# Graph convolutions of a four-layer graph network by chunks of nodes, with one-hot products in place of scatters

## The chip, the cores and the metric

The kernel runs on one core of a Trainium2 chip. The metric is the device time of one execution in microseconds (us); lower is better. The median of three runs of the kernel before is 9909.4 us (9895.91 to 9911.9).

## The reference

A graph of 100000 nodes with 128 float32 features and 50000 edges, sorted by destination. Four layers stand one behind the other, each of the form x = x + layer(normalised x): two graph convolutions (one layer, "L0"), attention over edges with a feed-forward part (L1), attention over edges (L2), and gated messages over edges (L3). The change concerns the two graph convolutions above all. Cut to them:

```python
def _gcn_layer(x, src, dst, norm, W, b):
    h = x @ W
    msg = h[src] * norm[:, None]
    out = jax.ops.segment_sum(msg, dst, num_segments=x.shape[0])
    return out + b
# src, dst are the 50000 edges and one loop per node; norm = dis[src] * dis[dst], dis = rsqrt(degree)
h = jax.nn.relu(_gcn_layer(x, src, dst, norm, W1, b1))
h = jax.nn.relu(_gcn_layer(h, src, dst, norm, W2, b2))
```

The kernel uses that the sum over edges and the product with W can change places: it sums rows of a table (features times dis) over the edges of each node, adds the node's own row, and then multiplies by W, by dis of the node, and adds the bias.

## The kernel before

Nodes are handled in 98 chunks of 1024 (128 partitions times 8 rows of 128 features, 512 KB), edges in 98 blocks of 512 (4 lanes of 128). The program is a chain of stages; each ends with a barrier of all engines (`phase`, L96). `walk` (L65) writes each engine's order inside a stage: a list of steps with a lag each, so that at time t a step with lag l handles item t - l, in six buffers.

Stages in order: constants; `degrees` (L294: in-degrees by one-hot products, and the flag `in_time`, which says that node chunks never run ahead of their edge blocks by over one block); `norm_nodes` (L414: layer norm, relu, times dis; SP writes each result twice, into the table L436 and into the accumulator of sums L437); graph convolution 1 and 2 (`gcn_layer`, L664); attention layer 1 (L1132); feed-forward (L1357); its addition (L1464); attention layer 2 (L1532); messages over edges (L1784); output (L1962).

A graph convolution does the following for each block of edges. SP loads the block's node numbers (L710) and a copy of its destinations on all partitions (L514). POOL gathers 4 times 128 source rows with indirect DMAs (L611). DVE builds `same`, a 0/1 matrix of which edges of the block have equal destinations (L529). PE multiplies the gathered rows by it (L577, 10 products of 128x128), so that each edge holds the sum of all that share its destination. ACT copies the sums (L589), and POOL adds them with 4 indirect DMAs into the accumulator in DRAM (L604); edges that are not the first of their destination go to spare rows. Where they go is worked out by `merge_place` (L540 to L555) in graph convolution 1 and kept in `dst_targets`; convolution 2 and both attention layers read it back with `merge_recall` (L563).

```python
walk(pool, n_blocks, [(0, fetch), (1, add)])
...
pass_over(pe, [(0, merge)], [(1, multiply), (0, turn_over)])
```

Beside the edges, 7 blocks behind, run the chunks of nodes: SP loads the accumulator (L727) once the scatters of the blocks concerned have landed, PE transposes it (L808, 8 transposes), ACT copies it (L831), PE multiplies by W (L818, 8 products), DVE scales and adds the bias (L779), ACT rectifies and scales (L841, convolution 1) or DVE adds the layer's input (L789, convolution 2), and SP stores the result (L734; in convolution 1 twice, into the next table and the next accumulator). Convolution 2 also has SP write zeros to the accumulator of attention layer 1 (L644).

A float32 product is two MATMUL instructions in the trace, a transpose is one. In the trace the numbers in names are left out: both convolutions are `gcn_together`, both attention layers `l_together`, `x` is any of x1 to x3.

## Time and profile before

| what | value |
|---|---|
| median of three runs | 9909.4 us |
| span of the profiled execution (its own time is given as this span alone) | 9901.2 us |
| PE, DVE, ACT, POOL busy | 65%, 54%, 46%, 60% of the span |
| matmuls, DVE, ACT, POOL instructions | 33125, 19346, 10009, 4715 |
| moved by DMA | 1810 MB, mean 183 GB/s |
| the two graph convolutions | from 643 to 3306 us of the span |

Busy time is the share of the span in which an engine had an instruction; register and semaphore work and the issue of DMAs by SP don't count. The granted clock is a share of TensorE's full 2.4 GHz; 0.50 is its lower level, 1.2 GHz, and a value between is a mix of the two over the stretch. The DMA share is the mean busy share of 16 DMA engines.

### The profile page before, as it was taken

Reading aid. Unit: us, or ns where it says so; the run is one execution under the profiler, and the core shown is the slowest. Engines: PE = TensorE matmul, PEld = TensorE weight load, DVE = VectorE, ACT = ScalarE, POOL = GpSimd, SP = SyncE. Lnnn points to the kernel's source line nnn. Section 1 sums busy time; section 2 is a strip of 40 time slices with the busy share of each in tenths; the row PEclk is TensorE's granted clock in tenths of the full one; section 3 lists DMA queues with packets and bytes.
Section 4 is the critical chain, followed back from the end, with each engine's and each line's share of the span. In section 5 each row is a group of like instructions: output and inputs, shape, how many; then the busy total and the mean of one; then the engine's idle time right before and its main releaser. Section 6 shows DMA issues by size and latency. Waiting matters only on the chain. (4 is left out here: it accounts for less than half of the span.)

```text
span 9901.2 us, 133476 instructions
## 1 busy us (share of the span) xinstructions
PE 6442.6 (65%) x33125; PEld 4915.7 (50%) x33125; DVE 5342.3 (54%) x19346; ACT 4528.1 (46%) x10009; POOL 5918.8 (60%) x4715
## 2 busy tenths in 40 slices
PE   6015555445455466777679974589999996666656
PEld 2015554444454455555554433466666664545456
DVE  8644444323333466666666642366666645555568
ACT  1852332311111266666653332356666655444479
POOL 0038888677777678777740000477777747888810
PEclk9557777767777788888889985678888877777789
DMA  1977777777778566666655569666666654444479
GB/s 46 373 252 175 182 187 181 197 199 218 221 212 219 163 167 179 175 179 181 173 151 153 153 217 359 196 172 177 176 181 181 177 154 79 71 71 71 68 269 361
DMA packets 958258, 1810.38 MB, mean 183 GB/s; under 512 B 216771, under 2 KB 467843, under 8 KB 957830
## 3 DMA queue, kind: packets, MB, share of 16 engines
q1 hardware_dynamic: 587910, 1495.60, 43.9%
q0 software_dynamic: 370048, 311.79, 21.3%
q14 instruction: 235, 1.93, 0.1%
q8 instruction: 65, 1.06, 0.0%
HBM read 999.45 MB, written 807.37 MB: 182 GB/s over the span
## 5 line engine op out<-in xcount | busy, mean ns | idle before, releaser
L611 POOL DMA_INDIRECT l_together_rows<-x,l_together_end x1568 | 1566.8, 999 | 1698.8 <-DMA l_together_end<-in_ends 1188.3
L577 PE MATMUL gcn_together_merge_psum<-gcn_together_rows,gcn_together_same 128*128 128x128 f32 x3920 | 774.1, 382 | 1715.2 <-DMA gcn_together_rows<-gcn_table,gcn_together_end 1709.3
L577 PEld LDWEIGHTS gcn_together_merge_psum<-gcn_together_rows,gcn_together_same 128*128 128x128 f32 x3920 | 731.2, 289 | 1757.8 <-issue 1079.8
L604 POOL DMA_INDIRECT gcn_sum<-gcn_together_sums,gcn_together_target x784 | 1261.6, 1609 | 290.2 <-issue 228.9
L604 POOL DMA_INDIRECT l_sum<-l_together_sums,l_together_target x784 | 1254.5, 1600 | 281.5 <-issue 240.3
L611 POOL DMA_INDIRECT gcn_together_rows<-gcn_table,gcn_together_end x784 | 798.5, 1018 | 911.0 <-DMA gcn_together_end<-in_ends 673.0
L779 DVE SCALAR_TENSOR_TENSOR gcn_together_y<-gcn_together_product,const_dis,const_rows 128x128 f32<-128x128 f32 x1568 | 423.3, 343 | 1410.5 <-PE gcn_together_product L818 786.7
L589 ACT ACTIVATE gcn_together_sums<-gcn_together_merge_psum 128x512 f32<-128x512 f32 x196 | 117.0, 597 | 1868.1 <-PE gcn_together_merge_psum L577 1204.6
L972 PE MATMUL l_together_kv<-const_matrices,l_together_edge_normed_T 128*128 128x256 f32 x1568 | 650.7, 544 | 423.0 <-DVE l_together_message L949 421.4
L146 DVE BATCH_NORM_STATS2 l_together_edge_ln_stats<-l_together_rows 128x6 f32<-128x128 f32 x1568 | 322.0, 278 | 998.2 <-DMA l_together_rows<-x,l_together_end 998.2
L604 POOL DMA_INDIRECT l_sum<-l_edges_sums,l_edges_target x392 | 646.1, 1648 | 133.6 <-issue 117.0
L208 ACT ACTIVATE l_together_edge_normed<-l_together_rows,l_together_edge_ln_shift,l_together_edge_ln_scale 128x128 f32<-128x128 f32 x1568 | 622.5, 484 | 1.1 <-DVE l_together_edge_ln_shift L200 1.1
L972 PEld LDWEIGHTS l_together_kv<-const_matrices,l_together_edge_normed_T 128*128 128x128 f32 x1568 | 354.0, 255 | 540.5 <-issue 371.5
L577 PE MATMUL l_together_merge_psum<-l_together_message,l_together_same 128*128 128x136 f32 x3920 | 524.7, 293 | 0.0
L611 POOL DMA_INDIRECT l_edges_rows<-x,l_edges_end x392 | 388.2, 990 | 217.9 <-issue 121.6
L577 PEld LDWEIGHTS l_together_merge_psum<-l_together_message,l_together_same 128*128 128x128 f32 x3920 | 507.3, 203 | 0.0
L1456 ACT ACTIVATE ffn_hidden<-ffn_up,const_columns 128x512 f32<-128x512 f32 x392 | 248.0, 684 | 428.5 <-PE ffn_up L1432 428.5
L818 PE MATMUL gcn_together_product<-const_matrices,gcn_together_acc_T 128*128 128x128 f32 x3136 | 425.2, 294 | 22.8 <-DVE gcn_together_y L779 20.6
L818 PEld LDWEIGHTS gcn_together_product<-const_matrices,gcn_together_acc_T 128*128 128x128 f32 x3136 | 416.5, 214 | 25.9 <-ACT gcn_together_acc_T L831 23.1
L1680 PE MATMUL l_together_product<-const_matrices,l_together_normed_T 128*128 128x128 f32 x1568 | 424.4, 356 | 0.0
L577 PE MATMUL l_edges_merge_psum<-l_edges_message,l_edges_same 128*128 128x128 f32 x1960 | 383.2, 382 | 11.7 <-ACT l_edges_sums L589 11.7
L577 PEld LDWEIGHTS l_edges_merge_psum<-l_edges_message,l_edges_same 128*128 128x128 f32 x1960 | 381.5, 300 | 12.9 <-issue 12.7
(225 smaller groups left out, 15507.9 us busy)
## 6 DMA issues: line engine op xcount, KB each, us to landing
l_together_acc<-l_sum SPq DMA_DIRECT2D x196, 544.0 KB, 6.0
gcn_together_acc<-gcn_sum SPq DMA_DIRECT2D x196, 512.0 KB, 6.0
l_together_xs<-x SPq DMA_DIRECT2D x196, 512.0 KB, 5.1
l_sum<-gcn_together_zeros SPq DMA_DIRECT2D x197, 272.0 KB, 4.9
l_sum<-l_together_zeros SPq DMA_DIRECT2D x197, 272.0 KB
norm_nodes_xs<-in_x SPq DMA_DIRECT2D x98, 512.0 KB, 5.8
gcn_table<-norm_nodes_out SPq DMA_DIRECT2D x98, 512.0 KB, 4.1
gcn_sum<-norm_nodes_out SPq DMA_DIRECT2D x98, 512.0 KB, 5.0
```

Source lines behind the costliest of these rows:

```text
L146: last = nc.vector.bn_stats(st["stats"][:, s, r, :], x[:, r, :])
L208: last = nc.scalar.activation(out[:, r, :], x[:, r, :], ACT.Relu, bias=st["shift"][:, s, r:r + 1], scale=st["scale"][:, s, r:r + 1])
L577: last = nc.tensor.matmul(st["psum"][:, to // 2, at:at + st["width"]], st["same"][:, s % 2, lane, to * P:(to + 1) * P], message(lane), sta ...
L589: nc.scalar.activation(st["sums"][:, s % 2, :, :].rearrange("p (b l) w -> p b (l w)", b=2), st["psum"][:, :, 0:2 * st["width"]], ACT.Copy) ...
L604: pool.indirect_dma_start(accumulator, bass.IndirectOffsetOnAxis(ap=st["target"][:, s, lane:lane + 1], axis=0), st["sums"][:, s % 2, lane, ...
L611: pool.indirect_dma_start(rows[:, lane, :], None, table, bass.IndirectOffsetOnAxis(ap=numbers[:, lane:lane + 1], axis=0)).then_inc(done, 16)
L779: last = nc.vector.scalar_tensor_tensor(out=y[:, r, :], in0=banks(product[:, :, :])[:, r, :], scalar=k["dis"][:, bass.ds(n * ROWS + r, 1)] ...
L818: last = nc.tensor.matmul(banks(product[:, :, :])[:, r, :], acc_T[:, r, :], weight, start=True, stop=True)
L972: nc.tensor.matmul(kv, st["normed_T"][:, lane, :], w_kv, start=bias is None, stop=True)
L1456: last = nc.scalar.activation(hidden[:, s % 2, f, :], up[s % 2][:, f, :], ACT.Relu, bias=k["col"][b])
L1680: last = nc.tensor.matmul(product[:, r * D:(r + 1) * D], normed_T[:, s % 2, h * LANES + r, :], k["W"]["l3_c"], start=False, stop=True)
```

## The change

The two graph convolutions no longer scatter. A new stage, `chunk_tables`, runs once ahead of `norm_nodes`: it writes the edges (source, destination, weight) to DRAM in order, works out at which edge each chunk of 1024 nodes begins, loads for each chunk the 640 edges from there on (98 small DMAs, each with an address read into a register, half on SP's queue and half on ACT's), transposes them on PE into tables of 128 partitions by 98 chunks by 5 tiles (`ends`, `near`, `weights`), and checks that all edges with a real destination are inside the windows below; the flag `in_time` is lowered if not. `weights` and the second half of `ends` are filled but read nowhere else.

`windows` gives for each of a chunk's 5 tiles of 128 edges the range of nodes that it may reach; for these inputs the ranges are 0 to 360, 152 to 656, 368 to 944, 592 to 1024 and 816 to 1024, 2080 nodes wide together.

In `gcn_chunks` POOL gathers 5 tiles per chunk. SP loads the chunk's rows of the table. PE adds, in PSUM, 8 products of the chunk's rows by the identity (which transposes them) and 10 products of gathered rows by one-hot matrices (5 tiles, two halves each). DVE makes the one-hot matrices with 5 comparisons. After that the chain is as before: ACT's copy, PE's product with W, DVE's scale and bias, ACT's or DVE's last step, one store.

`norm_nodes` and convolution 1 each store once instead of twice. Attention layer 1 now works out `dst_targets` with `merge_place`, since no scatter came before it. The branch on `in_time` covers the convolutions and attention layer 1 together; its other side is the old `gcn_layer` with `begin_sums` ahead.

```diff
+TILES = 5
+ROOM = TILES * P
+MARGIN = 4.4
+HOTS = 3
+def windows(n_nodes, n_edges):
+    each = n_nodes / n_edges
+    out = []
+    for i in range(TILES):
+        low = max(0, P * i * each - MARGIN * each * math.sqrt(P * i))
+        high = min(CHUNK, P * (i + 1) * each + MARGIN * each * math.sqrt(P * (i + 1)))
+        out.append((int(low) // ROWS * ROWS, -(-int(high) // ROWS) * ROWS))
...
+def chunk_tables(nc, k, dst_rows, src_rows, edge_weight, listed, n_blocks, n_chunks, n_nodes, reach):
+    n_pad = n_chunks * CHUNK
+    assert n_blocks <= P and n_chunks <= P
+    with phase(nc, "tables") as (sbuf, psum, sem):
...
+            def load_own(eng, chunks):
+                for c in chunks:
+                    at = eng.value_load(starts[0:1, c:c + 1], min_val=0, max_val=n_blocks * BLOCK)
+                    eng.dma_start(own[c:c + 1, :, :].rearrange("c e a -> c (e a)"),
+                                  listed[bass.ds(at, ROOM), :].rearrange("e a -> (e a)").unsqueeze(0)).then_inc(own_in, 16)
...
+                sp.wait_ge(kept, 32)
+                sp.wait_ge(starts_ready, 1)
+                load_own(sp, range(0, n_chunks, 2))
...
+                sp.dma_start(given[:, 0, :], src_rows).then_inc(given_in, 16)
+                sp.dma_start(given[:, 1, :], dst_rows).then_inc(given_in, 16)
+                sp.dma_start(given_weight[:, :], edge_weight.rearrange("b p l -> b (p l)")).then_inc(given_in, 16)
...
+                sp.dma_start(listed[0:n_blocks * BLOCK, :].rearrange("(b e) a -> b (e a)", e=BLOCK),
+                             in_order[:, :, :].rearrange("b e a -> b (e a)")).then_inc(kept, 16)
...
+                for a in range(4):
+                    for i in range(TILES):
+                        tile = own[:, i * P:(i + 1) * P, a] if a < 3 else own_near[:, i * P:(i + 1) * P]
+                        last = nc.tensor.transpose(turned[a][:, i * n_chunks:(i + 1) * n_chunks], tile, k["identity"][0:n_chunks, 0:n_chunks])
...
-def norm_nodes(nc, k, x, table, accumulator, n_chunks):
+def norm_nodes(nc, k, x, table, n_chunks):
...
-                    sp.dma_start(chunk_of(accumulator, n), flat(out[:, s, :, :])).then_inc(stored[s], 16)
...
+def begin_sums(nc, table, accumulator, n_chunks):
...
+def reach_mark(st, nc, dve, k, summed, n, s):
+    if reused(n, HOTS):
+        dve.wait_ge(summed, n - HOTS + 1)
+    for i, (a, b) in enumerate(st["reach"]):
+        last = nc.vector.tensor_scalar(reach_of(st, i, s % HOTS), k["node_numbers"][:, :, a:b],
+                                       k["near"][:, bass.ds(n, 1), i:i + 1].rearrange("p c i -> p (c i)"), None, ALU.is_equal)
+    last.then_inc(st["hot_ready"], 1)
+def ends_copy(nc, act, k, end, fetched, ready, n, s, width):
+    if reused(n, SLOTS):
+        act.wait_ge(fetched, n - SLOTS + 1)
+    nc.scalar.activation(end[:, s, 0:width], k["ends"][:, bass.ds(n, 1), 0:width].rearrange("p c w -> p (c w)"), ACT.Copy).then_inc(ready, 1)
+def gcn_chunks(nc, k, name, reach, table, zero_next, weight, bias, x, outs, n_chunks):
+    with phase(nc, name) as (sbuf, psum, sem):
+        end = sbuf("end", [P, SLOTS, TILES], I32)
+        rows = sbuf("rows", [P, SLOTS, TILES, D])
+        tab = sbuf("tab", [P, SLOTS, ROWS, D])
+        xs = sbuf("xs", [P, SLOTS, ROWS, D]) if x is not None else None
+        hot = reach_state(sbuf, sem, reach)
+        sum_T = sbuf("sum_T", [P, 2, ROWS, P])
+        y = sbuf("y", [P, 2, ROWS, D])
+        result = sbuf("result", [P, SLOTS, ROWS, D])
+        sums = [psum(f"sums{u}", [P, 2, 512]) for u in range(2)]
+        product = [psum(f"product{u}", [P, 2, 512]) for u in range(2)]
...
+                def load(n, s, turn):
+                    if reused(n, SLOTS):
+                        sp.wait_ge(summed, n - SLOTS + 1)
+                    sp.dma_start(flat(tab[:, s, :, :]), chunk_of(table, n)).then_inc(tab_in[s], 16)
+                    if x is not None:
+                        if reused(n, SLOTS):
+                            sp.wait_ge(finished, n - SLOTS + 1)
+                        sp.dma_start(flat(xs[:, s, :, :]), chunk_of(x, n)).then_inc(x_in[s], 16)
+                def clear(n, s, turn):
+                    if zero["acc"] is not None:
+                        each = zero["part"] // n_chunks
+                        zero_step(zero, sp, n * each, each)
+                def store(n, s, turn):
+                    sp.wait_ge(finished, n + 1)
+                    for out in outs:
+                        sp.dma_start(chunk_of(out, n), flat(result[:, s, :, :])).then_inc(stored[s], 16)
+                walk(sp, n_chunks, [(4, store), (0, load), (0, clear)])
+                zero_end(zero, sp)
+                for s in range(SLOTS):
+                    sp.wait_ge(stored[s], 16 * stores * uses(n_chunks, s))
+                def fetch(n, s, turn):
+                    if reused(n, SLOTS):
+                        pool.wait_ge(summed, n - SLOTS + 1)
+                    pool.wait_ge(end_ready, n + 1)
+                    pool.sem_inc(passed)
+                    gather(pool, rows[:, s, :, :], table, end[:, s, :], TILES, gathered[s])
+                walk(pool, n_chunks, [(0, fetch)])
...
+                def add_bias(n, s, turn):
+                    dve.wait_ge(multiplied, n + 1)
+                    if reused(n, 2):
+                        dve.wait_ge(finished, n - 1)
+                    for r in range(ROWS):
+                        last = nc.vector.scalar_tensor_tensor(out=y[:, s % 2, r, :], in0=banks(product[s % 2][:, :, :])[:, r, :],
+                                                              scalar=k["dis"][:, bass.ds(n * ROWS + r, 1)], in1=bias,
+                                                              op0=ALU.mult, op1=ALU.add)
+                    last.then_inc(biased, 1)
+                def add_own(n, s, turn):
+                    dve.wait_ge(biased, n + 1)
+                    dve.wait_ge(x_in[s], (turn + 1) * 16)
+                    if reused(n, SLOTS):
+                        dve.wait_ge(stored[s], turn * 16 * stores)
+                    nc.vector.scalar_tensor_tensor(out=flat(result[:, s, :, :]), in0=flat(y[:, s % 2, :, :]), scalar=0.0,
+                                                   in1=flat(xs[:, s, :, :]), op0=ALU.max, op1=ALU.add).then_inc(finished, 1)
+                walk(dve, n_chunks, [(0, lambda n, s, turn: reach_mark(hot, nc, dve, k, summed, n, s)), (2, add_bias)]
+                     + ([(2, add_own)] if x is not None else []))
+                def total(n, s, turn):
+                    pe.wait_ge(tab_in[s], (turn + 1) * 16)
+                    if reused(n, 2):
+                        pe.wait_ge(copied, n - 1)
+                    for r in range(ROWS):
+                        nc.tensor.matmul(banks(sums[s % 2][:, :, :])[:, r, :], tab[:, s, r, :], k["identity"][:, :],
+                                         start=r % LANES == 0, stop=False)
+                    pe.wait_ge(hot["hot_ready"], n + 1)
+                    pe.wait_ge(gathered[s], (turn + 1) * TILES * 16)
+                    for i, (a, b) in enumerate(hot["reach"]):
+                        for h in range(2):
+                            last = nc.tensor.matmul(sums[s % 2][:, h, :].rearrange("p (r q) -> p r q", q=P)[:, :, a:b], rows[:, s, i, :],
+                                                    reach_of(hot, i, s % HOTS)[:, h * LANES:(h + 1) * LANES, :],
+                                                    start=False, stop=i == TILES - 1)
+                    last.then_inc(summed, 1)
+                def multiply(n, s, turn):
+                    pe.wait_ge(copied, n + 1)
+                    if reused(n, 2):
+                        pe.wait_ge(biased, n - 1)
+                    for r in range(ROWS):
+                        last = nc.tensor.matmul(banks(product[s % 2][:, :, :])[:, r, :], sum_T[:, s % 2, r, :], weight, start=True, stop=True)
+                    last.then_inc(multiplied, 1)
+                walk(pe, n_chunks, [(0, total), (1, multiply)])
...
+                def copy(n, s, turn):
+                    act.wait_ge(summed, n + 1)
+                    if reused(n, 2):
+                        act.wait_ge(multiplied, n - 1)
+                    nc.scalar.activation(flat(sum_T[:, s % 2, :, :]), sums[s % 2][:, :, :].rearrange("p b w -> p (b w)"),
+                                         ACT.Copy).then_inc(copied, 1)
+                def rectify(n, s, turn):
+                    act.wait_ge(biased, n + 1)
+                    if reused(n, SLOTS):
+                        act.wait_ge(stored[s], turn * 16 * stores)
+                    for r in range(ROWS):
+                        last = nc.scalar.activation(result[:, s, r, :], y[:, s % 2, r, :], ACT.Relu,
+                                                    scale=k["dis"][:, bass.ds(n * ROWS + r, 1)])
+                    last.then_inc(finished, 1)
+                walk(act, n_chunks, [(0, lambda n, s, turn: ends_copy(nc, act, k, end, summed, end_ready, n, s, TILES)),
+                                     (3, copy)] + ([(4, rectify)] if x is None else []))
...
-def attend_compare(st, nc, dve, k, n, s, turn):
+def attend_compare(st, nc, dve, k, n, s, turn, places_known):
     dve.wait_ge(st["ends_in"][s], (turn + 1) * 16 * st["end_loads"])
     merge_compare(st["mg"], nc, dve, st["end"][:, s, LANES:], n, s, turn)
-    merge_recall(st["mg"], nc, dve, k["dst_targets"], n, s)
+    if places_known:
+        merge_recall(st["mg"], nc, dve, k["dst_targets"], n, s)
+    else:
+        merge_place(st["mg"], nc, dve, k, n, s, k["dst_targets"])
...
-                                (3, lambda n, s, turn: attend_compare(ed, nc, dve, k, n, s, turn)),
+                                (3, lambda n, s, turn: attend_compare(ed, nc, dve, k, n, s, turn, False)),
...
+        reach = windows(n_nodes, n_blocks * BLOCK)
+        chunk_tables(nc, k, dst_rows, src_rows, edge_weight, listed, n_blocks, n_chunks, n_nodes, reach)
+        norm_nodes(nc, k, x, gcn_table1, n_chunks)
+        def layers(together):
+            if together:
+                gcn_chunks(nc, k, "gcn1", reach, gcn_table1, None, k["W"]["gcn_w1"], k["row"]["gcn_b1"], None, (gcn_table2,), n_chunks)
+                gcn_chunks(nc, k, "gcn2", reach, gcn_table2, l1_sum, k["W"]["gcn_w2"], k["row"]["gcn_b2"], x, (x1,), n_chunks)
+            else:
+                begin_sums(nc, gcn_table1, gcn_sum1, n_chunks)
+                gcn_layer(nc, k, "gcn1_apart", ends, dst_rows, gcn_table1, gcn_sum1, None, k["W"]["gcn_w1"], k["row"]["gcn_b1"],
+                          None, (gcn_table2, gcn_sum2), n_blocks, n_chunks, False, False)
+                gcn_layer(nc, k, "gcn2_apart", ends, dst_rows, gcn_table2, gcn_sum2, l1_sum, k["W"]["gcn_w2"], k["row"]["gcn_b2"],
+                          x, (x1,), n_blocks, n_chunks, False, True)
...
```

## Rows read from the trace of the kernel before

**Rows 1.** The page's granted clock, in 40 slices of the span.

```profile
PEclk9557777767777788888889985678888877777789
```

**Rows 2.** Busy time by stage; columns: length, five engines, clock, DMA share, GB/s.

```profile
core 0: us, PE busy (x) PEld busy (x) DVE busy (x) ACT busy (x) POOL busy (x), PEclk, DMA share, GB/s
218.00:643.00 425.00, 0.00 (x0) 0.00 (x0) 252.30 (x1471) 352.62 (x981) 0.00 (x0) 0.50 0.98 363
643.00:1953.00 1310.00, 670.18 (x4312) 647.13 (x4312) 574.90 (x2451) 381.88 (x980) 1022.56 (x784) 0.75 0.71 177
1953.00:3306.00 1353.00, 668.25 (x4312) 645.49 (x4312) 481.46 (x1471) 159.56 (x197) 1037.56 (x784) 0.75 0.77 212
3306.00:5166.00 1860.00, 1257.69 (x7056) 1037.56 (x7056) 1147.09 (x4712) 1135.85 (x2845) 1420.06 (x1176) 0.85 0.63 171
5166.00:5860.00 694.00, 675.36 (x1568) 298.62 (x1568) 415.92 (x789) 249.79 (x395) 0.00 (x0) 0.99 0.50 150
6292.00:8120.00 1828.00, 1664.91 (x8111) 1140.30 (x8112) 1105.98 (x4403) 1100.69 (x2800) 1401.22 (x1176) 0.81 0.63 170
```

**Rows 3.** Who waited for whom, first graph convolution (700 to 1900 us): total, times, longest.

```profile
PE gcn_together_merge_psum L577 <- DMA gcn_together_rows<-gcn_table,gcn_together_end: 572.3, 92, 11.6
...
POOL gcn_sum L604 <- issue: 113.7, 373, 0.4
POOL gcn_together_rows L611 <- issue: 106.7, 350, 0.3
```

**Rows 4.** Groups by line and tile: busy us, mean ns | idle before, releasers.

```profile
L604 POOL DMA_INDIRECT gcn_sum<-gcn_together_sums,gcn_together_target x784 | 1261.6, 1609 | 290.2 <-issue 228.9
L611 POOL DMA_INDIRECT gcn_together_rows<-gcn_table,gcn_together_end x784 | 798.5, 1018 | 911.0 <-DMA gcn_together_end<-in_ends 673.0
...
L529 DVE TENSOR_SCALAR gcn_together_same<-gcn_together_key_rows,gcn_together_key 128x512 f32<-128x512 int32 x196 | 96.6, 493 | 0.0
L529 DVE TENSOR_SCALAR gcn_together_same<-gcn_together_key_rows,gcn_together_key 128x128 f32<-128x128 int32 x196 | 59.1, 302 | 133.3 <-PE gcn_together_merge_psum L577 124.4
L789 DVE SCALAR_TENSOR_TENSOR gcn_together_result<-gcn_together_y,gcn_together_xs 128x1024 f32<-128x1024 f32 x98 | 120.2, 1227 | 6.2
```

**Rows 5.** Timeline in the first graph convolution: start us, duration us, instructions merged.

```profile
1309.02 4.60 PE L577 MATMUL gcn_together_merge_psum<-gcn_together_rows,gcn_together_same 128*128 128x128 f32 x20 [11.08 <-DMA gcn_together_rows<-gcn_table,gcn_together_end]
...
1318.75 2.47 PE L577 MATMUL gcn_together_merge_psum<-gcn_together_rows,gcn_together_same 128*128 128x128 f32 x20 [1.65 <-DMA gcn_together_rows<-gcn_table,gcn_together_end]
...
1321.05 1.95 PE L818 MATMUL gcn_together_product<-const_matrices,gcn_together_acc_T 128*128 128x128 f32 x16
...
1321.84 2.43 ACT L841 ACTIVATE gcn_together_result<-gcn_together_y,const_dis 128x128 f32<-128x128 f32 x8
...
1324.18 1.00 ACT L831 ACTIVATE gcn_together_acc_T<-gcn_together_turned 128x1024 f32<-128x1024 f32 x1
1324.48 2.16 DVE L779 SCALAR_TENSOR_TENSOR gcn_together_y<-gcn_together_product,const_dis,const_rows 128x128 f32<-128x128 f32 x8 [1.22 <-ACT gcn_together_result L841]
```

**Rows 6.** Busy time of 6 us with few transfers but gathers, second attention layer.

```profile
6306.00:6312.00 6.00, 0.00 (x0) 0.00 (x0) 2.46 (x14) 3.22 (x10) 4.64 (x5) 0.50 0.21 55
```

**Rows 7.** Timeline: last transfer of one stage, first of the next, three times.

```profile
637.73 0.43 SPq L437 DMA_DIRECT2D gcn_sum<-norm_nodes_out  x1
643.21 0.34 SPq L710 DMA_DIRECT2D gcn_together_end<-in_ends  x1
...
1947.58 0.43 SPq L734 DMA_DIRECT2D gcn_sum<-gcn_together_result  x1
...
1953.00 0.34 SPq L710 DMA_DIRECT2D gcn_together_end<-in_ends  x1
...
3297.55 0.43 SPq L644 DMA_DIRECT2D l_sum<-gcn_together_zeros  x1
...
3306.33 0.35 SPq L885 DMA_DIRECT2D l_together_end<-in_ends  x1
```

**Rows 8.** Timeline of norm_nodes: one chunk's eight activations, and the next chunk's.

```profile
225.17 3.19 ACT L482 ACTIVATE norm_nodes_out<-norm_nodes_xs,norm_nodes_ln_shift,norm_nodes_scale 128x128 f32<-128x128 f32 x8 [0.44 <-DVE norm_nodes_ln_shift L460]
...
229.22 3.18 ACT L482 ACTIVATE norm_nodes_out<-norm_nodes_xs,norm_nodes_ln_shift,norm_nodes_scale 128x128 f32<-128x128 f32 x8 [0.44 <-DVE norm_nodes_ln_shift L460]
```

**Rows 9.** Place finding in one block: its first and last instruction of 11.

```profile
1302.31 0.29 DVE L540 CUSTOM_DVE_ANT_0 gcn_together_masked<-gcn_together_same,const_earlier 128x128 f16<-128x128 f32 x1
...
1304.57 0.17 DVE L554 TENSOR_TENSOR const_dst_targets<-gcn_together_step,gcn_together_key 128x4 f32 x1 [0.25 <-DVE gcn_together_step L546]
```

**Rows 10.** DVE's longest wait in the first attention layer (3450 to 5050 us).

```profile
DVE l_together_edge_ln_stats L146 <- DMA l_together_rows<-x,l_together_end: 489.7, 81, 9.8
```

190 lines of the change are left out of this document (168 added, 22 removed).

## Prediction

> **What bounds the kernel now.** The page's line of the granted clock [rows 1] shows 7 to 8 tenths from the third slice on, full speed only at the start and in the feed-forward stage; so the windows by stage come next [rows 2]. The two convolutions take 1310 and 1353 us, 2663 together, and are the only stages that the change rebuilds. In both PE and DVE are about half busy or less and the DMA share is 0.71 and 0.77, so none of these is full. POOL is: its 784 instructions are busy for 1022.6 us in convolution 1, and the waits say that it stands 0.30 us before each with nothing to wait for (113.7 / 373 and 106.7 / 350) [rows 3]. 1022.6 + 784 x 0.30 = 1258 of 1310 us. By block: four gathers at 1.018 + 0.30 and four scatters at 1.609 + 0.30 make 5.3 + 7.6 = 12.9 of the 13.4 us that a block takes [rows 4]. PE waits 572 us of 1200 for gathered rows [rows 3]: gather n+1 is queued on POOL ahead of scatter n, and the scatter needs the sums of n, so the rows come no earlier. The convolutions are bound by POOL, and the scatters are three fifths of it.
>
> **Outside the convolutions** the span holds 9901.2 - 2663 = 7238.2 us. The sum is made against this profiled execution; the median of the timed runs is 8.2 us above its span, and I add 8 at the end.
>
> **POOL after.** Per chunk five gathers, no scatter: 5 x 1.32 = 6.6 us. The scatters go altogether. What is late next has to be looked for.
>
> **PE after, per chunk, at full clock.** In float32 a product of 128 columns is two instructions. Twenty of them run in 2.47 us at the upper level and 4.60 us at the lower one, 16 products with W in 1.95 [rows 5]: 0.125 us per instruction. Wide ones come from the feed-forward stage: 1568 instructions of 512 columns in 675.4 us at clock 0.99 [rows 2], 0.431 us each, or 0.84 ns per column. The 8 products by the identity and the 8 by W are 32 instructions: 4.0 us. They replace 8 transposes (one instruction each) and the 8 by W. The one-hot products cover 2 x 1040 columns, 180, 252, 288, 216 and 104 per half: 4 x 1040 x 0.84 ns = 3.5 us, and 0.15 more because the narrowest costs the 0.125 floor. Sum 7.63, with 0.12 for the three hand-overs 7.75 us. That is more than POOL's 6.6, so PE becomes the bound, at 7.75 in place of 13.4 us.
>
> **The others per chunk.** DVE: an int32 comparison of 512 columns takes 493 ns and of 128 columns 302 [rows 4], 0.50 ns per column and some 0.15 us fixed when they follow closely; the five one-hot comparisons of 2080 columns cost about 1.75 us. With scale and bias 2.16 [rows 5] and, in convolution 2, the own rows 1.23 [rows 4] it is 5.1 us. ACT: copy 1.0, rectify 2.43 [rows 5], a small copy of ends 0.2: 3.7 us. Both are under 7.75. The waits added do not close a loop either: gathers of chunk n start once ACT has copied chunk n-4 and have about three periods to land; the marks for chunk n+1 are made in the period before PE needs them, with some 4 us to spare; SP, which has loads queued behind the store of chunk n-4, issues the table's rows over one period ahead. DMA: `norm_nodes` moves 363 GB/s at share 0.98 [rows 2], 1.42 us per 512 KB. A gather costs 0.25 us of all 16 engines (6 us x 0.21 for five) [rows 6]. Convolution 1: load, store, five gathers: 2.9 + 1.3 = 4.2 us. Convolution 2: two loads, one store and 544 KB of zeros, 2.13 MB: 5.9 + 1.3 = 7.2 us. At a period of 7.75 that would be share 0.93, far above the 0.77 that this mix had [rows 2]. Bounds for the period of convolution 2 are 7.6 (hidden wholly) and 10.5 (its 7.2 at a share of 0.69, nearer to the share before); I take 8.3, share 0.87, since loads here are issued ahead and no scatter stands between them.
>
> **Clock.** Both convolutions ran at a granted 0.75 [rows 2], a mix of 1.2 and 2.4 GHz: the first 20 products after 11.1 us of idle PE were at the lower level (4.60), the next 20 after 1.65 us of idle at the upper one [rows 5]. The feed-forward stage, busy for 675 of 694 us, had 0.99 [rows 2]. A PE that is the bound should look like that; 7.63 us counts it near 1.
>
> A rule bears on this. The Trainium skill, "TensorE: Matmul & The Clock Gate", Part 4, says that transposes in transpose mode do not count as activity for the clock; the change takes eight per chunk away. By it the clock would rise even where PE is not full, but the sum is the same.
>
> **Convolutions.** Start and end of a stage: 5.4 us between the last transfer of one stage and the first of the next [rows 7], 6.6 for the first gathers, about 8 for the last chunk's copy, product, bias and rectify, and landings; I take 25. Convolution 1: 98 x 7.75 + 25 = 785. Convolution 2: 98 x 8.3 + 25 = 838. Together 1623 for 2663.
>
> **chunk_tables.** New and alone on the path. Loads, casts and the ordered store: about 10 us (602 KB out, landings as in the gap of rows 7). Then 49 times on each of two queues an address read and a DMA. A DMA issue takes 0.43 us [rows 7]. No row shows a read by itself. Stage changes with one (5.48 and 8.78 us from issue to issue, the first and third of rows 7) against one without (5.42) put it between 0 and 3.4 us; nothing suggests that the wider gap is all its doing, as it also waits for zeros to land. I take 1.1, so 49 x 1.5 = 75 us. Tail: 20 small transposes, casts and sums, a barrier: 20. Sum 105; ends 45 and 225.
>
> **norm_nodes.** The second store goes, which takes DMA from 4.3 to 2.9 us per chunk. But two chunks' activations start 4.05 us apart with the queues still empty [rows 8]: the chain ACT, DVE, ACT is next. 98 x 4.05 + 12 = 409 of 425: -15. Ends -25 and 0.
>
> **Attention layer 1.** `merge_place` in place of the recall: 2.4 us of DVE per block (1302.31 to 1304.74) less 0.15 for the cast [rows 9]. POOL hides it: 1420 + 1176 x 0.30 = 1773 of 1860 us [rows 2], and DVE itself waits 490 of 1600 us for gathered rows, 5 us a block [rows 10]. Targets are made two blocks ahead of the scatter. If that cover were gone it would cost 98 x 2.2 = 216. I take +10; ends 0 and 216. Constants, `degrees` and one branch less: +1.
>
> **Sum.** 7238 + 1623 + 105 - 15 + 10 + 1 = 8962, as a timed median 8970 us.
>
> **Rivals.**
> Clock stays mixed (0.12). For it: attention layer 2 has PE busy for 1665 of 1828 us and still only 0.81 [rows 2]. Against: it mixes in 3-row bf16 products, which this loop has not. At 0.75 a chunk takes 7.63 / 0.75 + 0.1 = 10.3, both convolutions 2069, total 9416.
> Transfers bind convolution 2 (0.11): at 10.5 us a chunk 1054 in place of 838, total 9186.
> POOL is held up by DVE (0.10). A gather takes 1018 ns on average here, and four comparisons a block already ran beside it; they are of the fast kind, 0.50 ns per column where the sum of two tensors takes 1227 ns for 1024 [rows 4]. If instead each of the new comparisons stopped POOL for its whole length, POOL would take 6.6 + 1.75 = 8.35 us: 196 x 8.35 + 50 = 1687, total 9034. The Trainium skill, "SBUF — State Buffer", "Who interferes with whom", states such a lock: a comparison of this kind takes the port pair that GpSimd needs to write descriptors. The average above speaks for a mild form at most.
> Address reads at their upper end (0.08): 9090. Placing not hidden in attention layer 1 (0.05): 9176.
> Slower than before (0.03): PE at the lower level throughout, as right after a long idle [rows 5]. 32 instructions at 0.23 and 4160 columns at 1.68 ns make 14.4 us, 14.5 with hand-overs: 2892 for the convolutions, total 10239. It decides from a period of (2663 - 50 - 101) / 196 = 12.8 us, a mean clock under 0.6.
> The change does not do what it says (0.01): if one edge fell outside its window, the flag would send all to the old layers run one part after the other. From the reference's inputs, a chunk has at most 557 edges and all 50000 lie inside. Otherwise 196 x (13.1 + about 4.3) for the parts alone, over 11000.
>
> **The numbers.** The forecast keeps 0.50 and gives the time. The range from 8830 (both convolutions at 7.6, tables at 45) to 9320 holds all but most of the mixed clock, the half clock and the other branch. A measurement of this kernel tells 0.2%, 20 us, from no change. Faster 0.95, same 0.01, slower 0.04.
>
> **What would show it.** Right: no scatter in the convolutions; PE busy above 90% of both and granted above 0.9; MATMUL at 0.125 us for 128 columns; POOL near 80% with its waits for PE's sums; convolution 1 at 785, convolution 2 somewhat longer with DMA share 0.85 to 0.9; `norm_nodes` at 4.05 us a chunk; attention layer 1 within 20 us of 1860. Wrong: PE waiting for gathered rows, for the table's rows or the marks; a clock near 0.75; gathers well over 1.02 us; more than 2 us from one small load in `chunk_tables` to the next on a queue.

## The result and the profile after

The changed kernel takes 8813.2 us, the median of four runs (8803.0 to 8833.2), against 9909.9 us for four runs of the kernel before on the same chip: a ratio of 0.890, 95% interval 0.8889 to 0.8912. The profiled execution took 8809.8 us, its span 8808.1. The forecast was 8970 with a range from 8830: the gain was larger than foreseen by 157 us, and the time lies just under the range.

The busy time by stage of the changed kernel, beside [rows 2]; columns: length, the five engines, clock, DMA share, GB/s. The stages are in order `chunk_tables`, `norm_nodes`, convolution 1, convolution 2, attention layer 1; the last two rows are stretches inside the convolutions.

```profile
core 0: us, PE busy (x) PEld busy (x) DVE busy (x) ACT busy (x) POOL busy (x), PEclk, DMA share, GB/s
219.00:308.00 89.00, 4.89 (x28) 3.92 (x28) 10.68 (x34) 0.00 (x0) 0.10 (x1) 0.50 0.07 22
308.00:732.00 424.00, 0.00 (x0) 0.00 (x0) 252.29 (x1471) 352.65 (x981) 0.00 (x0) 0.50 0.68 242
732.00:1456.00 724.00, 708.92 (x5096) 678.40 (x5096) 381.26 (x1275) 350.06 (x983) 509.19 (x490) 0.99 0.56 187
1456.00:2184.00 728.00, 708.36 (x5096) 677.90 (x5096) 501.82 (x1374) 109.79 (x196) 551.13 (x490) 0.99 0.96 331
2184.00:4064.00 1880.00, 1268.31 (x7056) 1046.24 (x7056) 1360.07 (x5790) 1134.97 (x2845) 1435.36 (x1176) 0.85 0.63 169
800.00:1400.00 600.00, 600.00 (x4343) 574.80 (x4341) 325.74 (x1089) 298.86 (x839) 437.73 (x419) 1.00 0.58 191
1520.00:2120.00 600.00, 600.00 (x4343) 574.80 (x4342) 428.74 (x1173) 92.91 (x166) 472.28 (x420) 1.00 1.00 343
```

The two convolutions took 1310 and 1353 us [rows 2] and now take 724 and 728, 1452 together; the forecast was 785 and 838. Inside them PE is busy for 600 of 600 us at a granted clock of 1.00. In convolution 2 the DMA share is 1.00 too, with no loss: PE does as many instructions in 600 us (4343) as in convolution 1.

The page's granted clock and the convolutions' group of gathers, beside [rows 1, 4]; columns of a group: busy us, mean ns, idle before and what ended it. The fives at the start are the stages with few matmuls or none, and the nines from the fifth slice to the tenth are the convolutions, where there were sevens and a six.

```profile
PEclk9558999999788888889997557888888777777799
...
L801 POOL DMA_INDIRECT gcn_rows<-gcn_table,gcn_end x980 | 1060.3, 1082 | 877.6 <-ACT gcn_end L1084 592.2
```

Two periods of convolution 2 in the timeline: start us, duration us. A burst is a group of instructions that run one behind the other; a product is two of them. The 16 instructions of a chunk's products with W start at 1804.50, the 16 of the products by the identity at 1806.31, the 20 of the one-hot products at 1808.09, and the next chunk's products with W at 1811.68.

```profile
1801.63 1.23 DVE L1175 SCALAR_TENSOR_TENSOR gcn_result<-gcn_y,gcn_xs 128x1024 f32<-128x1024 f32 x1
1802.07 1.61 POOL L801 DMA_INDIRECT gcn_rows<-gcn_table,gcn_end  x1 [0.30 <-issue]
1802.77 1.81 DVE L1074 TENSOR_SCALAR gcn_hot<-const_node_numbers,const_near 128x360 f32<-128x360 f32 x5
...
1803.99 1.19 POOL L801 DMA_INDIRECT gcn_rows<-gcn_table,gcn_end  x1 [0.30 <-issue]
...
1804.50 1.97 PE L1209 MATMUL gcn_product<-const_matrices,gcn_sum_T 128*128 128x128 f32 x16
...
1805.47 0.95 POOL L801 DMA_INDIRECT gcn_rows<-gcn_table,gcn_end  x1 [0.30 <-issue]
...
1806.31 1.95 PE L1190 MATMUL gcn_sums<-const_identity,gcn_tab 128*128 128x128 f32 x16
...
1808.09 3.75 PE L1197 MATMUL gcn_sums<-gcn_hot,gcn_rows 128*128 128x180 f32 x20
...
1811.68 0.52 PE L1209 MATMUL gcn_product<-const_matrices,gcn_sum_T 128*128 128x128 f32 x3
```

The bursts overlap in these rows: one of 16 lasts 1.97 us, but the next starts 1.81 us after it. From start to start the three take 1.81 + 1.78 + 3.59 = 7.18 us, which is the whole period. 32 instructions of 128 columns take 3.59 us, 0.112 each, where the forecast had 0.125; no hand-over between the groups costs anything.

Two gathers of the five in a period are longer than the 0.95 us of the others: one that starts while DVE adds the own rows (1.61) and one that starts while DVE makes the marks (1.19). POOL takes 472.3 us for its gathers and 127.7 us of issue in convolution 2's 600 us, so it never stands still either. What that costs is the question of most of the experiments.

### The profile page after: what moved, and what is told of

The parts are those of the page before. It is cut to its first block and busy times, and to the rows that moved or that the text cites. A ratio compares the mean times of both kernels' runs of the same rounds, so it can differ in the third digit from the quotient of the medians.

```text
span 8808.1 us, 134369 instructions
## 1 busy us (share of the span) xinstructions
PE 6544.0 (74%) x34721; PEld 4997.3 (57%) x34721; DVE 5393.7 (61%) x19185; ACT 4448.2 (51%) x10009; POOL 4938.7 (56%) x4131
## 5 line engine op out<-in xcount | busy, mean ns | idle before, releaser
L801 POOL DMA_INDIRECT gcn_rows<-gcn_table,gcn_end x980 | 1060.3, 1082 | 877.6 <-ACT gcn_end L1084 592.2
L1366 PE MATMUL l_together_kv<-const_matrices,l_together_edge_normed_T 128*128 128x256 f32 x1568 | 631.2, 529 | 341.0 <-DVE l_together_message L1343 339.7
L1164 DVE SCALAR_TENSOR_TENSOR gcn_y<-gcn_product,const_dis,const_rows 128x128 f32<-128x128 f32 x1568 | 423.3, 344 | 551.0 <-PE gcn_product L1209 551.0
L1197 PE MATMUL gcn_sums<-gcn_hot,gcn_rows 128*128 128x180 f32 (+4 forms) x3920 | 740.7, 345 | 7.8 <-DMA gcn_rows<-gcn_table,gcn_end 7.8
L1190 PE MATMUL gcn_sums<-const_identity,gcn_tab 128*128 128x128 f32 x3136 | 385.9, 277 | 442.1 <-DMA gcn_tab<-gcn_table 442.1
L1197 PEld LDWEIGHTS gcn_sums<-gcn_hot,gcn_rows 128*128 128x128 f32 x3920 | 668.1, 192 | 68.4 <-issue 8.4
L1190 PEld LDWEIGHTS gcn_sums<-const_identity,gcn_tab 128*128 128x128 f32 x3136 | 369.2, 193 | 442.4 <-DMA gcn_tab<-gcn_table 442.4
L1222 ACT ACTIVATE gcn_sum_T<-gcn_sums 128x1024 f32<-128x1024 f32 x196 | 200.7, 1024 | 666.7 <-PE gcn_sums L1197 666.7
L2313 PE MATMUL l_edges_turned<-const_identity,l_edges_normed 128*128 128x128 f32 x392 | 107.0, 427 | 414.3 <-ACT l_edges_normed L227 414.3
L1232 ACT ACTIVATE gcn_result<-gcn_y,const_dis 128x128 f32<-128x128 f32 x784 | 239.8, 388 | 309.8 <-DVE gcn_y L1164 309.8
```

What stands on the lines that cost most here:

```text
L801: pool.indirect_dma_start(rows[:, lane, :], None, table, bass.IndirectOffsetOnAxis(ap=numbers[:, lane:lane + 1], axis=0)).then_inc(done, 16)
L1164: last = nc.vector.scalar_tensor_tensor(out=y[:, s % 2, r, :], in0=banks(product[s % 2][:, :, :])[:, r, :], scalar=k["dis"][:, bass.ds(n * ...
L1190: nc.tensor.matmul(banks(sums[s % 2][:, :, :])[:, r, :], tab[:, s, r, :], k["identity"][:, :], start=r % LANES == 0, stop=False)
L1197: last = nc.tensor.matmul(sums[s % 2][:, h, :].rearrange("p (r q) -> p r q", q=P)[:, :, a:b], rows[:, s, i, :], reach_of(hot, i, s % HOTS) ...
L1232: last = nc.scalar.activation(result[:, s, r, :], y[:, s % 2, r, :], ACT.Relu, scale=k["dis"][:, bass.ds(n * ROWS + r, 1)])
L1366: nc.tensor.matmul(kv, st["normed_T"][:, lane, :], w_kv, start=bias is None, stop=True)
```

## The experiments

Three theories say what limits the convolutions and what comes next. A: PE's own instructions set the period, and less work on PE gives time back one for one. B: in convolution 2 the transfers bind, with the share at 1.00. C: POOL, lengthened by DVE's marks (the 0/1 matrices that it writes for the one-hot products), is the next bound, right below PE. Below, a stretch inside a stage is read for the mean of a gather g, and the stage is compared with POOL's own sum, 98 x 5 x (g + 0.30) + 25 us, where 0.30 is the issue and 25 the ends that the forecast took.

**Transposes in place of products by the identity** (16 instructions a chunk become 8).

```diff
-                                         start=r % LANES == 0, stop=False)
+                                         start=r % LANES == 0, stop=False, is_transpose=True)
```

> The 8 products of a chunk's own rows by the identity become transposes, one instruction each in place of two; everything else stays. Theory A (PE sets the period of 7.18 us in both convolutions): 8 x 0.112 us less on PE, a period of 6.28 us in both, 2 x 88 us less, some 8637 us. Theory B (transfers, at share 1.00 in convolution 2, bind there too): convolution 1 at 6.3 us a chunk, convolution 2 stays at 7.1 to 7.2, some 8725 us. Theory C (POOL, whose five gathers take 7.17 us a chunk in convolution 2 where the marks stretch them, binds too): convolution 2 stays at 7.1 us, convolution 1 comes to the 6.6 to 6.7 us that its gathers take, some 8760 us.

Measured: 8729.6 us (8728.2 to 8742.6), ratio 0.8813, 0.8798 to 0.8827. Busy time and waits inside convolution 1 and 2:

```profile
800.00:1350.00 550.00, 530.12 (x3667) 500.08 (x3666) 326.31 (x1086) 288.20 (x830) 423.24 (x417) 0.99 0.64 209
1500.00:1950.00 450.00, 417.69 (x2825) 387.83 (x2824) 329.37 (x902) 71.61 (x128) 352.46 (x321) 0.99 0.99 350
```

```profile
POOL gcn_rows L801 <- issue: 123.7, 406, 0.3
PE gcn_sums L1197 <- DMA gcn_rows<-gcn_table,gcn_end: 19.8, 17, 2.4
```

PE would need 7.18 - 8 x 0.112 = 6.28 us a chunk, 8637 in all. It got 84 us of the 176 and now waits for gathered rows. The total is nearly what B gives (8725) and 30 us under C's figure (8760), but the split is not B's: B leaves convolution 2 at 728 and puts convolution 1 at 637, while they took 670 and 711. POOL is busy or issuing for 547 of 550 us, and its sum gives 669 (g = 423.24 / 417 = 1.015) and 710 (g = 1.098). That is C, by this run alone with the marks as the cause only suspected.

**Fewer marks**, with and without the transposes. From the fourth chunk on only the marks of the last tile are made; the other four tiles keep those of an earlier chunk, so the sums are those of other nodes and these two runs are for timing alone.

```diff
     for i, (a, b) in enumerate(st["reach"]):
+        if reused(n, HOTS) and i < TILES - 1:
+            continue
         last = nc.vector.tensor_scalar(reach_of(st, i, s % HOTS), k["node_numbers"][:, :, a:b],
```

> From the fourth chunk on DVE writes the marks of the last tile only (208 of 2080 columns); the other four tiles keep the marks of an earlier chunk, so the sums are those of other nodes. Products, gathers and transfers are unchanged. If the marks stretch the gathers, gathers near 1.6 us vanish and the mean falls from 1.08 to about 0.96 us. PE sets the period (theory A) or transfers do (B): no change of time, 8813 us within 0.2%. If POOL co-binds convolution 2 (C): up to 5 us less, as PE holds 7.18 anyway.

> Transposes as in the first run and the marks of the last tile only. It parts B from C where the first run leaves convolution 2 at 7.1 us: under B it stays there with gathers at 0.96 us; under C both convolutions go to 6.3 us (PE 6.28, five gathers 5 x 1.26 = 6.3), 8640 us.

Measured: 8811.1 us without the transposes and 8649.2 with them, one run each. Without them nothing moves, though the gathers' mean falls from 1082 to 1019 ns: PE alone holds the period at 7.18. With them PE is full again in convolution 1 and busy for 441 of 450 us in convolution 2, where POOL's sum, held up by the additions that are left, gives 659 of the 662 us. The version with transposes and few marks, both convolutions:

```profile
800.00:1300.00 500.00, 499.94 (x3509) 475.68 (x3508) 192.12 (x714) 275.97 (x800) 378.86 (x398) 1.00 0.67 219
1500.00:1950.00 450.00, 441.25 (x3043) 413.85 (x3042) 251.65 (x694) 77.19 (x138) 344.57 (x347) 1.00 1.02 378
```

The stages are 637 and 662 us, and the 80 us against the transposes alone come from leaving DVE's marks out. A bound by transfers is excluded: convolution 2 moved 378 GB/s here where it had moved 350 and 343. C holds: what kept the transposes' full gain back was POOL, and what lengthened POOL was DVE.

**Zeros moved to convolution 1** (with the transposes), the direct test of B: it takes 272 KB twice a chunk out of convolution 2.

```diff
-gcn_chunks(nc, k, "gcn1", reach, gcn_table1, None,
-gcn_chunks(nc, k, "gcn2", reach, gcn_table2, l1_sum,
+gcn_chunks(nc, k, "gcn1", reach, gcn_table1, l1_sum,
+gcn_chunks(nc, k, "gcn2", reach, gcn_table2, None,
```

> Transposes, and the zeros of attention layer 1's accumulator are written in convolution 1 in place of 2. Under B convolution 2 has 1.57 MB and convolution 1 1.60 MB a chunk, both near share 0.9 at 6.3 us, so both go to about 6.3 us and the run to 8640 us. Under C it equals the first run.

Measured: 8758.4 us (8743.2 to 8766.7), ratio 0.8837, 0.8822 to 0.8852, so 29 us slower than the transposes alone.

```profile
800.00:1350.00 550.00, 533.27 (x3675) 498.95 (x3674) 326.53 (x1083) 290.66 (x832) 423.21 (x417) 1.00 0.90 293
1500.00:1950.00 450.00, 410.85 (x2752) 383.52 (x2751) 318.96 (x874) 70.48 (x126) 354.25 (x315) 0.97 0.79 264
```

Convolution 1 took 667 us with the zeros in it and the share at 0.90, against 670 without. Convolution 2, with the share down from 0.99 to 0.79, took 724 instead of 711. 11 of the 24 us between the spans of the two profiled executions lie in the convolutions; the other 13 lie behind them, and their cause stays open. The load on DMA moved and the time did not follow it; the gathers did (g = 1.125 for 1.098). B falls in both directions.

**What lengthens a gather.** The timeline's rows tell it. Of the 420 gathers of the changed kernel from 1520 to 2120 us, 84 start while DVE is adding the own rows (L1175, two inputs in SBUF); they are longer than 0.95 us by 0.66 on average, up to 0.99, which is 0.14 less than what the addition still had to run. 85 start while DVE is making marks (L1074), and are longer by 0.23. The other 251 are not longer by more than 0.01, and among them are 70 that were already running when the addition began, and 96 that start during the scale and bias, which read one tensor from PSUM and one from SBUF. From 800 to 1400 us, where nothing is added, 132 of 419 start in the marks, longer by 0.30 on average and up to 0.94; none of the other 287 is. So in these stretches DVE holds a gather that comes second, and does not touch one that came first.

The run with transposes shows an exception. From 800 to 1350 us 66 of its gathers were running when the marks began, and 23 of them are longer by more than 0.03 us, up to 0.17. One of these starts 0.22 us ahead of the marks:

```profile
1162.85 2.16 DVE L1164 SCALAR_TENSOR_TENSOR gcn_y<-gcn_product,const_dis,const_rows 128x128 f32<-128x128 f32 x8 [2.45 <-PE gcn_product L1209]
...
1164.71 1.12 POOL L801 DMA_INDIRECT gcn_rows<-gcn_table,gcn_end  x1 [0.30 <-issue]
1164.93 1.81 DVE L1074 TENSOR_SCALAR gcn_hot<-const_node_numbers,const_near 128x360 f32<-128x360 f32 x5
```

No gather that was running when an addition began is longer by more than 0.02 us, in any run here.

**Marks from two tensors**, to see whether marks that read two inputs leave POOL alone (with the transposes).

```diff
-        last = nc.vector.tensor_scalar(reach_of(st, i, s % HOTS), k["node_numbers"][:, :, a:b],
-                                       k["near"][:, bass.ds(n, 1), i:i + 1].rearrange("p c i -> p (c i)"), None, ALU.is_equal)
+        last = nc.vector.scalar_tensor_tensor(out=reach_of(st, i, s % HOTS), in0=k["node_numbers"][:, :, a:b],
+                                              scalar=k["near"][:, bass.ds(n, 1), i:i + 1].rearrange("p c i -> p (c i)"),
+                                              in1=st["ones"][:, :, a:b], op0=ALU.is_equal, op1=ALU.mult)
```

> Transposes as in t1_transpose, and the marks are made by an operation on two tensors (compared with the scalar, times a tile of ones) in place of the fast one-tensor comparison; same result. The few-marks run put the marks' hold on POOL at some 80 us for both convolutions. If only the fast form holds POOL, the gathers fall to a mean near 0.96 us, the period of both convolutions to PE's 6.3 us and the run to about 8650 us, though DVE takes 2.3 to 2.5 us for the marks in place of 1.8. If any marks beside the gathers hold POOL, or for as long as they run, the mean gather stays at 1.05 us or more and the run at 8730 us or above.

Measured: 8740.0 us (8734.9 to 8744.7), ratio 0.8825, 0.881 to 0.884.

```profile
800.00:1350.00 550.00, 511.33 (x3548) 481.53 (x3547) 400.45 (x1046) 282.60 (x810) 427.43 (x403) 1.00 0.62 201
1500.00:1950.00 450.00, 424.58 (x2902) 394.58 (x2901) 410.02 (x923) 73.90 (x132) 349.83 (x329) 1.00 1.00 360
```

They do not leave it alone. In convolution 1 the gathers got longer (g = 1.061 for 1.015) and the stage 22 us longer, 692. Convolution 2 went the other way, 693 for 711, mostly since the additions held fewer gathers: from 1500 to 1950 us 43 of 329, where they had held 56 of 321. Of the 122 gathers that began there during marks 101 lost nothing; 56 of these began in the first 0.08 us of a mark instruction and 45 in its last 0.12. Marks of this form take 2.9 us a chunk for 1.8. They differ from the others in one thing: of the 69 gathers that were running when they began, from 800 to 1350 us, none is longer by more than 0.02.

**Narrower windows**, 1792 columns for 2080, in which all 50000 edges still lie; with the transposes, and once with marks from two tensors as well.

```diff
-MARGIN = 4.4
+MARGIN = 3.2
```

> Transposes, and the margin of the windows 3.2 in place of 4.4: 1792 columns in place of 2080, all edges still inside; same result. PE needs 0.48 us less a chunk (5.8 us). If POOL binds after the transposes, the period follows only its gathers, held by some 14% fewer marks: at most 20 us less than t1_transpose, 8710 to 8730 us. If PE bound there, 90 us less, about 8640.

> All three edits: transposes, marks on two tensors, margin 3.2. PE needs 5.8 us, DVE 5.5. If POOL is not held, its five gathers at 0.95 + 0.30 us are a floor of 6.25 us in both convolutions: 8640 us, the same as f1_stt within 10 us. Below 8620 would say that POOL has no such floor.

Measured: 8704.1 us (8702.7 to 8713.8), ratio 0.8793, 0.8778 to 0.8808; with marks from two tensors 8747.2 (8737.8 to 8756.6), ratio 0.8832, 0.8817 to 0.8847. Narrow windows save 25 us on the transposes alone, 5 more than was expected at most. With marks from two tensors the 8640 us of a POOL that is not held are far off: convolution 2 has g = 1.138. Both stages of the first, and the waits from 800 to 1350 us:

```profile
732.00:1387.00 655.00, 599.52 (x4312) 583.37 (x4312) 369.93 (x1276) 341.02 (x984) 483.23 (x490) 0.97 0.64 206
1387.00:2073.00 686.00, 603.50 (x4312) 578.56 (x4312) 489.36 (x1374) 109.93 (x193) 514.58 (x490) 0.98 0.98 352
```

```profile
PE gcn_sums L1197 <- DMA gcn_rows<-gcn_table,gcn_end: 32.9, 20, 3.0
```

PE waits more than before, so the gain is not PE's: the shorter marks catch fewer gathers and hold them for less. This is the fastest version that computes the whole, 109 us under the changed kernel. POOL's sum beside the measured stages of all these runs (the last two columns in us):

| run | stage | g, us | 490 x (g + 0.30) + 25 | measured |
|---|---|---|---|---|
| changed kernel | 1 / 2 | 1.045 / 1.124 | 684 / 723 | 724 / 728 |
| transposes | 1 / 2 | 1.015 / 1.098 | 669 / 710 | 670 / 711 |
| and few marks | 1 / 2 | 0.952 / 0.993 | 638 / 659 | 637 / 662 |
| and zeros early | 1 / 2 | 1.015 / 1.125 | 669 / 723 | 667 / 724 |
| and marks from two tensors | 1 / 2 | 1.061 / 1.063 | 692 / 693 | 692 / 693 |
| transposes, narrow | 1 / 2 | 0.987 / 1.044 | 655 / 684 | 655 / 686 |
| narrow, two tensors | 1 / 2 | 0.996 / 1.138 | 660 / 730 | 659 / 728 |

Only convolution 1 of the changed kernel lies above its sum by more than 5 us, because PE binds it. In convolution 2 it leaves POOL no room: both are full there, and only the run with few marks tells that PE is the one that counts.

**Windows of all 1024 nodes**: 5120 columns for 2080, to measure PE's slope.

```diff
-MARGIN = 4.4
+MARGIN = 100.0
```

> The changed kernel with every window at the full 1024 nodes: 5120 columns of marks and of one-hot products a chunk in place of 2080; same result. PE as the bound (theory A): 3040 more columns at 1.67 ns (two instructions of 0.83) are 5.1 us, a period of 12.3 us in both convolutions, 1000 us more, about 9815 us, as slow as the kernel before within 1%. DVE has 1.6 us more of marks, which a PE-bound loop hides. If instead POOL or transfers held a large part of the period of 7.18, the growth would be smaller, down to 900 us or less.

Measured: 9786.7 us, one run.

```profile
900.00:1700.00 800.00, 800.00 (x3413) 484.32 (x3413) 360.71 (x858) 234.73 (x659) 312.63 (x329) 1.00 0.34 113
```

329 gathers in 800 us make a period of 12.16 us, 4.98 more for 2 x 3040 columns: 0.82 ns per column of an instruction, against the 0.84 of the forecast, with PE busy throughout. A holds wherever PE is above POOL.

**Parts outside the convolutions.** Three runs price one part each. First, the second store put back into `norm_nodes`.

```diff
                     sp.dma_start(chunk_of(table, n), flat(out[:, s, :, :])).then_inc(stored[s], 16)
+                    sp.dma_start(chunk_of(accumulator, n), flat(out[:, s, :, :])).then_inc(stored[s], 16)
```

> The changed kernel, but norm_nodes stores each result twice again, into the table and into the accumulator that the branch taken does not read. If a loop of ACT and DVE of 4.25 us a chunk sets norm_nodes, it takes 424 us as in both kernels, with the DMA share back from 0.68 to 0.98, and the run stays at 8813 us within 0.2%. If transfers had set it before, 10 us or more come on.

Measured: 8809.7 us (8808.7 to 8812.0), ratio 0.889, 0.8875 to 0.8905.

```profile
308.00:732.00 424.00, 0.04 (x2) 0.00 (x0) 252.34 (x1473) 352.58 (x981) 0.00 (x0) 0.50 0.98 364
```

The store costs nothing: 424 us at a share of 0.98 as at 0.68. The changed kernel's timeline in the middle of the stage shows why, and the one of the kernel before in the same stretch.

```profile
559.91 3.18 ACT L672 ACTIVATE norm_nodes_out<-norm_nodes_xs,norm_nodes_ln_shift,norm_nodes_scale 128x128 f32<-128x128 f32 x8 [0.60 <-DVE norm_nodes_ln_shift L650]
...
564.14 3.18 ACT L672 ACTIVATE norm_nodes_out<-norm_nodes_xs,norm_nodes_ln_shift,norm_nodes_scale 128x128 f32<-128x128 f32 x8 [0.60 <-DVE norm_nodes_ln_shift L650]
```

```profile
562.42 3.18 ACT L482 ACTIVATE norm_nodes_out<-norm_nodes_xs,norm_nodes_ln_shift,norm_nodes_scale 128x128 f32<-128x128 f32 x8 [0.60 <-DVE norm_nodes_ln_shift L460]
...
566.64 3.19 ACT L482 ACTIVATE norm_nodes_out<-norm_nodes_xs,norm_nodes_ln_shift,norm_nodes_scale 128x128 f32<-128x128 f32 x8 [0.60 <-DVE norm_nodes_ln_shift L460]
```

Chunks stand 4.23 and 4.22 us apart, with one store or two, each after 0.60 us of waiting for DVE; the two chunks of [rows 8], at the stage's start, were 4.05 apart after 0.44. So ACT and DVE bound the stage before the change too, though the DMA share was 0.98.

Second, all 98 address reads and small loads on SP's queue instead of half on ACT's.

```diff
-                load_own(sp, range(0, n_chunks, 2))
+                load_own(sp, range(0, n_chunks))
...
-                load_own(act, range(1, n_chunks, 2))
```

> The changed kernel, but all 98 small loads of chunk_tables, each with its address read, go through SP's queue. If reading an address and issuing set the pace (1.23 us a pair on each of two queues now), 98 x 1.23 = 121 us in place of 65, chunk_tables takes 145 us in place of 89 and the run 8869. If the landing of the transfers sets it, the stage stays near 89 us.

Measured: 8865.4 us (8862.7 to 8868.3), ratio 0.8945, 0.893 to 0.896: 52 us more. The first and the last issue of these loads on SP's queue in the changed kernel's timeline (49 in all), and then the first burst of the run with one queue:

```profile
229.30 1.57 SPq L488 DMA_DIRECT2D tables_own<-listed  x2
...
289.28 0.26 SPq L488 DMA_DIRECT2D tables_own<-listed  x1
```

```profile
230.35 9.50 SPq L488 DMA_DIRECT2D tables_own<-listed  x8
```

49 pairs in 60.2 us are 1.23 us a pair, in one queue as in two, which run beside each other.

Third, `merge_place` in attention layer 1 of the kernel before.

```diff
-    merge_recall(st["mg"], nc, dve, k["dst_targets"], n, s)
+    if st["end_loads"] == 2:
+        merge_place(st["mg"], nc, dve, k, n, s, k["dst_targets"])
+    else:
+        merge_recall(st["mg"], nc, dve, k["dst_targets"], n, s)
```

> The kernel before, with nothing changed but that attention layer 1 works out its targets with merge_place, as the changed kernel does, though convolution 1 has kept them. If the 20 us that attention layer 1 gained (1860 to 1880 us) are the price of the placing, the stage grows to 1880 us here too and the run by 20 us (0.2%), with POOL's gathers and scatters some 15 us longer together. If they come from elsewhere (what runs ahead of the stage, where tensors lie), the stage stays at 1860 us and the run at 9908.

Measured: 9929.3 us (9916.0 to 9941.7, ten runs) against 9910.7 of the kernel before, ratio 1.0023, 1.0013 to 1.0033.

```profile
3306.00:5186.00 1880.00, 1271.67 (x7056) 1048.22 (x7056) 1357.70 (x5787) 1134.69 (x2845) 1438.41 (x1176) 0.85 0.62 169
```

The layer takes 1880 us for 1860, as in the changed kernel. DVE does 210 us more, and POOL, with the same 1176 instructions, is busy 18 us longer than in [rows 2], all of it in its gathers (mean 1034 ns for 1011). The placing is hidden but not free. That its price is paid through POOL is argued from these 18 us; no run here keeps POOL's gathers as they were.

## Why the prediction was right, and where it was wrong

**Right.** POOL bound the convolutions, the scatters went, and PE became the bound, with DVE, ACT and SP beneath it. The clock rose from 0.75 to 1.00, as a full PE had it in the feed-forward stage. (The line of the clock before [rows 1] is at 7 to 8 tenths from the fourth slice on, not from the third.) No rival took place: the clock did not stay mixed, the transfers did not bind, the other side of the branch was not taken.

**Wrong: PE's term, "0.125 us per instruction".** The mechanism held and this size did not. It came from the duration of a burst divided by its count, and that duration holds the tail of the last instruction, which runs beside the next burst. From start to start the 32 instructions take 0.112 us each. [rows 5] already had it: the 20 instructions start at 1318.75 and what follows them at 1321.05, 2.30 / 20 = 0.115. Hand-overs (0.12) cost nothing, and the one-hot products took 3.59 us for 3.65. The period was 7.18 for 7.75, so 98 x 2 x 0.57 = 112 us too much. (The terms as written, 4.0, 3.5 and 0.15, add up to 7.65 and not 7.63.)

**Wrong: convolution 2's "I take 8.3".** The surcharge for transfers over 7.75, 98 x 0.55 = 54 us, was zero. The share of 0.69 that the upper end went by was what POOL's pace had let through, not a limit: the changed kernel moves the same mix at share 1.00, 343 GB/s, and with PE shortened 378. The ends of the stages were some 5 us shorter. These terms make the convolutions 1452 for 1623, 171 less, and are more than the whole miss of 8962 - 8808 = 154.

**Wrong: the range.** Both errors pointed up and the range's lower end carried only a part of them, the PE term by 0.15 of the 0.57 us. The lower end was no bound: no start-to-start time stood under it. It also took only the convolutions and `chunk_tables` at their lower ends; with `norm_nodes` at -25 and attention layer 1 at 0 the same sum gives 8807.

**`norm_nodes`, "98 x 4.05 + 12 = 409".** It took 424. The mechanism was right, ACT and DVE come next, but the cadence was read from the stage's first chunks; in its middle it is 4.22, and there the store removed was already hidden. 14 us too little.

**`chunk_tables`, 105** (45 to 225). It took 89.4: 10.4 us to the first load, 49 pairs at 1.23 and not 1.5, and 19 of tail for 20. (With its own 10 and 20 us for start and tail the ends come to 51 and 218, not 45 and 225.)

**Attention layer 1, +10** (0 to 216). It was +20. The cover named, POOL, hid the placing, as said; but POOL itself got longer. (DVE's wait there is 5.8 us a block, 490 / 1600 x 1860 / 98, and not 5.) The rest of the program was 9 us longer than before, and the cause stays open. Sum: -171 - 16 + 14 + 10 + 9 = -154.

**The rival "POOL is held up by DVE"** (0.10, 9034). It did not decide the time, and its mechanism is real. Its size was wrong in both ways: the marks lengthen gathers by 0.48 us a chunk in convolution 1 (132 x 0.30 / 83.6 chunks), not by their whole 1.75, while the own-row addition, not counted, lengthens one by 0.66. Hidden under PE's 7.18 us it costs nothing; with PE at 6.28 leaving the marks out is worth 80 us. The Trainium skill, "SBUF — State Buffer", "Who interferes with whom", says that the order of issue decides who blocks. The 70 gathers that ran ahead of an addition and lost nothing, beside the 84 behind one, of which 83 were held, agree. The marks from one tensor agree in the changed kernel but not with the transposes, where 23 of 66 gathers that came first were longer, and there the measurement decides. The same section says that an instruction with two inputs in SBUF contends with a GpSimd instruction that reads SBUF, and it infers that the writing of descriptors is left alone. The additions and the marks from two tensors hold gathers here. A gather also reads its row numbers from SBUF (`gcn_end`), so this agrees with what is said of readers; no run here tells whether the writing is held as well.

**The rule on transposes** ("TensorE: Matmul & The Clock Gate", Part 4, in the Trainium skill, by which transposes in transpose mode do not count for the clock). With eight of them put back per chunk the granted clock inside the convolutions stayed at 0.99 and, with few marks, 1.00. Whether they count no run here tells, since 36 other instructions a chunk run beside them.

## What to carry to other kernels

Take the time of one instruction on a full engine from the starts of two bursts that follow each other, and from the middle of a stage, not from a burst's duration or the first pass. When an engine that bound a stage is relieved, the DMA share it had is no measure of what the transfers can do. Before shortening the new bound, look how far below the next one lies and what stretches it: here 0.9 us less on PE gave half, because POOL lay within it and DVE's instructions held its gathers.

## What the runs showed of the hardware

An indirect gather of 128 rows of 512 bytes takes POOL 0.95 us plus 0.30 of issue. In the changed kernel it is held only if it starts while DVE runs an addition of two tensors in SBUF (1.23 us; held by 0.66 us on average, up to 0.99) or marks of 0.32 to 0.51 us each (by 0.23 to 0.30); scale and bias, with one input in PSUM, never hold it. With marks from two tensors the gathers that began in the first 0.08 us or the last 0.12 of one mostly lost nothing. Marks from one tensor can also lengthen a gather that is already running, by up to 0.17. How much a stage loses so depends on where the gathers fall in its period, and other changes shift that: convolution 2 got 13 us longer without the zeros, and 18 us shorter with marks that take DVE longer. What fixes those positions stays open; a version that orders POOL's gathers around DVE's instructions wasn't tried.

The run with transposes gives the same sums, so a float32 transpose can open an accumulation in a bank of PSUM to which float32 products then add. A small load (640 edges) with an address read costs its queue 1.23 us, measured at 49 and at 98 loads on SP's queue.
